# Adapters inside two attentions, and the second attention opened during the first one's last products

## What was changed

The adapters of batches 0 to 2 are cut into rounds (transpose xa, router lo, down product hd, weights transposed wt and spread wb, up product up, transpose xb), and each round takes a side slot in one of the steps 80 to 124 of the first attention, which has 128. Their layernorms, the two-expert choice, the roots and the GELUs are put between the steps of VectorE and ScalarE. The adapters of batch 3 do the same in the units of the second attention. The second attention's weights are loaded four units before the end of the first, and its first two projections and its first row maxima are issued among the quarters of the last V product and the four tiles of the last output projection. Buffers and PSUM banks are moved to allow for it. The core of the diff:

```diff
+ADAPTER_STEPS = {80: ("xa", 0), 81: ("lo", 0), 82: ("hd", 0), 88: ("wt", 0), 89: ("wb", 0), 90: ("up", 0),
+                 92: ("xa", 1), 93: ("lo", 1), 94: ("hd", 1), 100: ("wt", 1), 106: ("wb", 1), 108: ("up", 1),
+                 109: ("xa", 2), 110: ("lo", 2), 112: ("hd", 2), 117: ("wt", 2), 118: ("wb", 2), 119: ("up", 2),
+                 122: ("xb", 0), 123: ("xb", 1), 124: ("xb", 2)}
+ADAPTER_EARLY = {1: "lo", 4: "wt", 5: "wb", 6: "up", 9: "xb"}
+ADAPTER_LATE = {0: "xa", 1: "hd"}
...
 def side_of(s):
...
+    if s in ADAPTER_STEPS:
+        return *ADAPTER_STEPS[s], 0
...
-        QB, KB, OB = 4, 5, 6
+        QB, KB, OB = 7, T1, (4, 6)
...
-            sp.wait_ge(s["wo_last"], QT)
+            sp.wait_ge(s["pv_done"], UNITS0 - VP)
             for dst, src in ((wq1, a["Wq_slots"]), (wk1, a["Wk_slots"]), (own_group, a["tail_consts"])):
...
+            def adapter_round(kind, c):
+
+                if kind in ("xa", "xb"):
+                    pe.wait_ge(s["ln1_ready" if kind == "xa" else "ln2_ready"], c + 1)
+                    for t in range(QT):
+                        last = tr(ps[:, T1, t * P:(t + 1) * P], xn[:, QT * c + t, :], ident)
+                elif kind == "lo":
+                    pe.wait_ge(s["xa_done"], c + 1)
+                    for t in range(QT):
+                        last = mm(ps[:, T1, t * E:(t + 1) * E], turned_x[:, t * P:(t + 1) * P], wr0[:], start=True, stop=True)
+                elif kind == "hd":
+                    last = mm(ps[:, T1, :], wd[:].rearrange("p e r -> p (e r)"), turned_x, start=True, stop=True)
+                elif kind == "wt":
+                    pe.wait_ge(s["aw_done"], c + 1)
+                    for t in range(QT):
+                        last = tr(ps[0:E, T1, t * P:(t + 1) * P], adapter_wgt[:, t, :], ident)
+                elif kind == "wb":
+                    pe.wait_ge(s["wT_done"], c + 1)
+                    last = mm(ps[:, T1, :], expert_of_row, wT, start=True, stop=True)
+                else:
+                    pe.wait_ge(s["hw_done"], c + 1)
+                    for t in range(QT):
+                        o = ps[:, T1, t * P:(t + 1) * P]
+                        mm(o, hidden[:, t * P:(t + 1) * P], wu[:], start=True, stop=False)
+                        last = mm(o, wT[:, t * P:(t + 1) * P], bu[:], start=False, stop=True)
+                return last
...
-            for c in range(B - 1):
-                transpose_xn(0, c)
-            pe.wait_ge(s["x1_done"], QT)
-            for c in range(B - 1):
-                router(c, wr0, c + 1)
-            transpose_xn(0, B - 1)
-            router(B - 1, wr0, B)
...
-            for c in range(3):
-                adapters_up(c)
-            transpose_xn(1, 0)
-            adapters_up(3)
...
+            def last_outputs(t):
+
+                pe.wait_ge(s["o_done"], UNITS0)
+                for j in range(PAIRS):
+                    last = mm(ps[:, OB[0], t * P:(t + 1) * P], big[:, (UNITS0 - PAIRS + j) % RING, t * P:(t + 1) * P],
+                              wo0[:, j, :], start=(j == 0), stop=(j == PAIRS - 1))
+                last.then_inc(s["wo_last"], 1)
...
             def unit1(u):
...
                 if ahead:
                     max1(z, 0)
+                if u == -1:
+                    last_outputs(3)
+                if u in ADAPTER_EARLY:
+                    kb_free(ADAPTER_EARLY[u], B - 1, 0)
+                    adapter_round(ADAPTER_EARLY[u], B - 1).then_inc(s["side_done"], 1)
                 if next_one:
                     q1_proj(y)
...
+                if u in ADAPTER_LATE:
+                    kb_free(ADAPTER_LATE[u], B - 1, 0)
+                    adapter_round(ADAPTER_LATE[u], B - 1).then_inc(s["side_done"], 1)
...
+            for t in range(STEPS + QT + 1):
+                if t < STEPS:
+                    scores(t)
...
+                if t == STEPS + 1:
+                    pe.wait_ge(s["second_loaded"], 16 * LOADS1)
+                    q1_proj(0)
+                    pe.wait_ge(s["ev1"], STEPS)
+                    kv1_proj(0)
+                if t == STEPS + 2:
+                    q1_proj(1)
+                if t > QT:
+                    pv((t - 1) // QT - 1, (t - 1) % QT)
+                if t == STEPS + 2:
+                    max1(0, 0)
+                    kv1_proj(1)
+                if t == STEPS + 3:
+                    max1(0, 1)
...
+            max1(0, 2)
+            last_outputs(0)
+            max1(0, 3)
+            last_outputs(1)
+            rows1(0)
+            last_outputs(2)
+            for u in range(-1, UNITS1):
                 unit1(u)
...
+            def adapter_gates(c):
+
+                act.wait_ge(s["lg_shifted"], c + 1)
+                af(adapter_routing[1], adapter_routing[0], ACT.Exp).then_inc(s["lg_exp"], 1)
+
+            def adapter_gelu(c):
+
+                act.wait_ge(s["hd_done"], c + 1)
+                af(hidden, hidden, ACT.Gelu_apprx_tanh).then_inc(s["h_gelu"], 1)
...
                 if t < STEPS and rounds_of(t) is not None:
                     high(*rounds_of(t))
...
+                if t in (77, 108, 121):
+                    roots(*{77: (0, 2 * QT), 108: (2 * QT, 3 * QT), 121: (0, 3 * QT)}[t])
+                if ADAPTER_STEPS.get(t - 1, ("", 0))[0] == "lo":
+                    adapter_gates(ADAPTER_STEPS[t - 1][1])
+                if ADAPTER_STEPS.get(t - 1, ("", 0))[0] == "hd":
+                    adapter_gelu(ADAPTER_STEPS[t - 1][1])
...
+                if u in (-1, 7):
+                    roots(NT - QT, NT)
+                if u == 1:
+                    adapter_gates(B - 1)
+                    adapter_gelu(B - 1)
...
+            def adapters_between(t):
+
+                if t in (75, 76, 107):
+                    c = {75: 0, 76: 1, 107: 2}[t]
+                    dve.wait_ge(s["wo_added"], QT * (c + 1))
+                    ln_moments(c, {75: None, 76: (0, 2 * QT), 107: (2 * QT, 3 * QT)}[t])
+                if t in (78, 109):
+                    inverse(*{78: (0, 2 * QT), 109: (2 * QT, 3 * QT)}[t])
+                if t in (78, 79, 109):
+                    ln_apply({78: 0, 79: 1, 109: 2}[t], "ln1_ready")
+                for c, first in enumerate((83, 95, 112)):
+                    if first <= t < first + 6:
+                        adapter_weights(c, t - first + 1)
...
             def unit1(u):
...
+                if u in (2, 3):
+                    for part in range(3 * u - 5, 3 * u - 2):
+                        adapter_weights(B - 1, part)
+                if u == -1:
+                    dve.wait_ge(s["wo_last"], QT)
+                    xb = x[:, NT - QT:NT, :]
+                    tt(xb, xb, ps[:, OB[0], :].rearrange("p (t d) -> p t d", t=QT), ALU.add).then_inc(s["x1_done"], 1)
+                    dve.wait_ge(s["x1_done"], 1)
+                    ln_moments(B - 1, (NT - QT, NT))
...
```

More of the change, by code:

```diff
@@ L188, in build @@
         flat_prob = prob[:].rearrange("p s h k -> p (s h k)")
-        lg, gate, g2, eq, hot, wgt = (flat_prob[:, S + i * NT * E:S + (i + 1) * NT * E].rearrange("p (t e) -> p t e", e=E)
-                                      for i in range(6))
+        routing = [flat_prob[:, S + i * NT * E:S + (i + 1) * NT * E].rearrange("p (t e) -> p t e", e=E) for i in range(6)]
+        wgt = routing[5]
+        turned_x, hidden = kvf[:, 0:S], kvc[:].rearrange("p b c -> p (b c)")[:, 0:S]
+        wT = kvf[0:E, 0:S]
+        adapter_routing = [kvf[:, S + i * QT * E:S + (i + 1) * QT * E].rearrange("p (t e) -> p t e", e=E) for i in range(6)]
+        adapter_wgt = adapter_routing[5]
         red = sb("red", [P, NT])
         wsum = sb("wsum", [P, NT])
+        adapter_red = red[:, 0:QT]
         flat_big = pT[:].rearrange("p s k q -> p (s k q)")
@@ L299, in build @@
                         v_no[r] = (name, v_taken[name])
+        kb_order = []
+        for u in range(-3, UNITS1):
+            if u in ADAPTER_EARLY:
+                kb_order.append((ADAPTER_EARLY[u], B - 1, 0))
+            if u + 3 < UNITS1:
+                kb_order.append(("kv", u + 3, 0))
+            if u in ADAPTER_LATE:
+                kb_order.append((ADAPTER_LATE[u], B - 1, 0))
+            if extra_of(u) is not None:
+                kb_order.append(extra_of(u))
+        for r in kb_order:
+            if r[0] in ("xa", "lo", "hd", "wt", "wb", "up", "xb"):
+                side_no[r] = len(side_no)
         pr_order, side_order = list(pr_no), list(side_no)
@@ L515, in pv @@
                     last.then_inc(s["pv_done"], 1)
[L517 to L563, removed]
@@ L619, in extra_taken, with kb_free @@
                     pe.wait_ge(s["oT_copied"], b + 1)
-                else:
-                    pe.wait_ge(s["x3_done"], b + 1)
+                elif kind == "wo":
+                    pe.wait_ge(s["x3_done"], b + 1)
+                else:
+                    wait_taken(pe, kind, b, half)
+            def kb_free(*r):
+                n = kb_order.index(r)
+                if n > 0:
```

(252 more changed lines are left out.)

242 lines of the change are left out of this document (67 added, 175 removed).

## What the kernel has to compute

```python
# x (4, 512, 128), ctx (4, 154, 128), mask (4, 1, 1, 154), all float32
def xattn0(ctx, xl, ...):                 # 16 heads of 64
    xn, latn = _layernorm(ctx, ln1_w, ln1_b), _layernorm(xl, ln2_w, ln2_b)
    q = latn @ Wq
    k, v = jnp.split(jnp.concatenate([xn, latn], axis=1) @ Wkv, 2, axis=-1)   # 666 keys
    ...
    return softmax(q k^T / 8) v @ Wo

def ffn0(x, Wr, br, Wd, bd, Wu, bu):      # the adapters: 8 experts of rank 16, 2 chosen
    gates = jax.nn.softmax(x @ Wr + br)
    topk_vals, topk_idx = jax.lax.top_k(gates, 2)
    topk_vals = topk_vals / jnp.sum(topk_vals, axis=-1, keepdims=True)
    for e in range(8):
        w = jnp.sum(topk_vals * (topk_idx == e), axis=-1)
        out = out + w[..., None] * (x + gelu(x @ Wd[e] + bd[e]) @ Wu[e] + bu[e])
    return out

def xattn1(query, key, value, mask, ...): # 16 heads of 8, 154 keys, masked softmax, output @ Wo + bo
    ...
def ffn1(x, router_w, w1, v1, w2, bias):  # 8 experts, 352 wide, gated GELU, 2 chosen
    ...

x = x + xattn0(ctx, _layernorm(x))
x = x + ffn0(_layernorm(x))
x = x + xattn1(_layernorm(x), ctx, ctx, mask)
x = x + ffn1(_layernorm(x))
```

## The kernel as it stood

| what | before |
|---|---|
| median of 3 runs | 1153.85 us (1153.25 to 1153.9) |
| the profiled execution's own time, and its span | 1153.61 us, 1151.8 us |
| busy over the span: TensorE, VectorE, ScalarE, GpSimd | 1068.4, 665.9, 588.1, 177.8 us |
| mean granted TensorE clock, share of full speed | 0.966 |
| TensorE busy with the adapters' products (L562 6.4, L569 5.7, L581 6.0, L585 3.6, L590 3.9, L596 12.6, L597 12.7), 676 to 782 us | 50.9 us |
| TensorE busy with the last output projection (L554) | 7.4 us |

### Its profile

One profiled execution on the slowest core, in us unless ns is written; L12 is line 12 of the kernel. 1 busy time (PEld: TensorE's weight loads), 2 busy tenths in 40 slices (PEclk: granted clock), 3 DMA queues, 4 the chain that ended last, 5 costly groups with the idle time before them and its releaser, 6 DMA issues.

```text
span 1151.8 us, 18380 instructions
## 1 busy us (share of the span) xinstructions
PE 1068.4 (93%) x6720; PEld 727.6 (63%) x6720; DVE 665.9 (58%) x1413; ACT 588.1 (51%) x1186; POOL 177.8 (15%) x515
## 2 busy tenths in 40 slices
PE   1899999999999999999999998968887699999998
PEld 1566666666666666666766655644444478888887
DVE  5666666656656566666556647556665565444443
ACT  0466666656666656666566643046665432222222
POOL 4321211112111112111111100024222000000000
PEclk9999999999999999999999997579999799999999
DMA  6000000000000000000000002000000000000001
GB/s 151 1 1 1 1 1 1 2 1 1 1 1 1 1 1 1 1 1 2 1 1 1 1 1 63 1 0 1 1 1 1 1 1 20 19 19 19 19 20 37
DMA packets 22752, 11.49 MB, mean 10 GB/s; under 512 B 7841, under 2 KB 22289, under 8 KB 22673
## 3 DMA queue, kind: packets, MB, share of 16 engines
q1 hardware_dynamic: 19553, 8.86, 3.0%
q10 hardware_dynamic: 3120, 1.57, 0.5%
HBM read 9.38 MB, written 1.05 MB: 9 GB/s over the span
## 4 chain that ended last, share of the span: by engine, by line
PE 86%; DVE 7%; ACT 4%; issue 2%; DMA 1%; POOL 0%; SPq 0%; DVEq 0%; ACTq 0%
PE ps L512 16%; PE ps L473 12%; PE ps L486 11%; PE ps L788 7%; PE ps L494 4%; PE ps L780 4%; PE ps L782 4%; PE ps L781 4%; PE ps L415 2%; PE ps L416 2%; PE ps L417 2%; PE ps L452 2%; PE ps L612 2%; ACT pT L917 2%; PE ps L675 1%
## 5 line engine op out<-in xcount | busy, mean ns | idle before, releaser
L1141 DVE TENSOR_REDUCE nmax<-ps 128x1 f32<-128x666 f32 x256 | 206.0, 846 | 94.6 <-PE ps L473 94.6
L845 ACT ACTIVATE prob<-ps,nmax 128x666 f32<-128x666 f32 x256 | 207.4, 820 | 11.5 <-DVE nmax L1141 11.5
L512 PE MATMUL ps<-pT,v 128*64 128x512 f32 x768 | 192.4, 609 | 0.7 <-DVE big L1160 0.7
L486 PEld LDWEIGHTS ps<-consts,prob 128*128 128x128 f32 x1024 | 110.0, 141 | 107.9 <-ACT prob L845 67.3
L1154 DVE COPY pT<-ps 128x512 f32<-128x512 f32 x128 | 88.6, 692 | 149.3 <-PE ps L486 149.3
L473 PE MATMUL ps<-qk 64*128 64x334 f32 x1536 | 155.6, 334 | 1.2 <-issue 0.8
L861 ACT COPY pT<-ps 128x512 f32<-128x512 f32 x128 | 75.0, 586 | 154.9 <-PE ps L496 154.9
L486 PE MATMUL ps<-consts,prob 128*128 128x128 f32 x1024 | 141.0, 280 | 4.8 <-DVE v L1128 4.6
L473 PEld LDWEIGHTS ps<-qk 64*128 64x128 f32 x1536 | 119.6, 189 | 36.3 <-issue 26.8
L1447 POOL COPY prob_tail<-prob 128x26 f32<-128x26 f32 x256 | 53.1, 207 | 401.0 <-ACT prob L845 401.0
L1005 ACT ACTIVATE pT<-ps 128x512 f32<-128x512 f32 x64 | 38.3, 598 | 132.3 <-PE ps L782 125.9
(11 more groups left out here) (199 smaller groups left out, 1550.8 us busy)
## 6 DMA issues: line engine op xcount, KB each, us to landing
v<-in_L_ffn_w_dram SPq DMA_DIRECT2D x8, 176.0 KB, 2.3
v<-in_L_ffn_v_dram SPq DMA_DIRECT2D x8, 176.0 KB, 2.3
big<-in_L_xattn_Wkv_dram ACTq DMA_DIRECT2D x2, 512.0 KB, 9.7
v<-in_L_ffn_w_dram SPq DMA_DIRECT2D x16, 64.0 KB, 2.3
out_dram<-big SPq DMA_DIRECT2D x4, 256.0 KB, 2.3
x<-in_x_dram SPq DMA_DIRECT2D x1, 768.0 KB, 10.1
big<-in_L_xattn_Wq_dram ACTq DMA_DIRECT2D x1, 512.0 KB, 5.8
wo<-in_L_xattn_Wo_dram SPq DMA_DIRECT2D x1, 512.0 KB
```

Of the source, the lines that this page charges most:

```text
L486: last = tr(ps[:, T0 + h, k * P:(k + 1) * P], prob[:, t % 3, h, k * P:(k + 1) * P], ident)
L512: last = mm(ps[DH0 * h:DH0 * h + DH0, PVB, :], v0[:, u // VP % 2, k, P * (u % VP) + DH0 * h:P * (u % VP) + DH0 * h + DH0], pT[:, u % 2, i, ...
L845: af(prob[:, t % 3, h, :].rearrange("p (c k) -> p c k", c=2), scores_view(h), ACT.Exp, bias=nmax[:, t % 3, h:h + 1], accum_out=den[:, t % ...
L1141: rd(nmax[:, t % 3, h:h + 1], scores_view(h), AX.XY, ALU.max, negate=True).then_inc(s["m_done"], 1)
```

## Forecast, written ahead of the run

The prediction took TensorE to bound the first attention until the last scores, with a serial stage behind it. 62 us saved less 43 of new cost made it 19 to 21 us faster: 1133 us, range 1117 to 1148.

## Timing with the edit

About level: a run takes 0.39% less time than it did.

The changed kernel takes 1149.44 us, median of 6 executions (1146.63 to 1150.17), against 1153.67 us before (1153.04 to 1153.93): ratio 0.9961, 95% interval 0.9948 to 0.9974. That is 4.2 us faster, where 20.7 were forecast. The profiled execution took 1149.83 us, its span is 1147.6 us.

The account below looks back on a forecast made before the run.

Parts of the forecast that it names:

- About 62 us go.: Between the last V product and the second attention's first full unit: 89 us shrink to some 27, saving about 62 us.
- Three batches go into a stage with no idle TensorE: +24 us.: First attention: adapter products of three batches, about 8 us each at full clock, add 24 us of TensorE time.
- Six square roots and GELUs at 1.5 us each: +9.: First attention, ScalarE: each brings two table loads of 1283 ns among the exponentials, counted 1.5 us each, adding 9 us.
- VectorE's pieces are cut to about the idle 2 us of a step: +1.: First attention, VectorE: inserted pieces about fit the idle 2 us of a step, adding 1 us.
- strongest way to the other side: Inserted VectorE chains delay row maxima, some 18 us showing per batch for four batches: about 1175 us; slower given 0.07.
- The fourth batch falls into units of about 8 us, part hides: +9.: Second attention: the fourth batch, its moments, routing chain and three table switches partly hide in handover-bound units, adding 9 us.

## Afterwards

### Why the prediction was wrong

The forecast was 1133 us, in a range of 1117 to 1148, with 62 us given back between the two attentions less 43 us of new cost. The kernel takes 1149.44 us, against 1153.67 before. The direction held; what the change gives was right (64.0 us), and what it costs was too small by 18 us (43 forecast, 39.4 and 22.0 measured): 13 of them lie in the second attention, where 9 us were forecast and 22.0 measured.

**Main cause.** The work that was taken out of the serial stage costs nearly as much where it was put. The last V product starts 39.4 us later than before; 2.0 us of it are the opening's own first products and 1.4 us a lag that is there ahead of the first adapter round, so 36.0 are left, where the forecast had 34. The twelve units between the second attention's fourth and sixteenth query projection take 22.0 us longer (102.9 before, 124.9 after). Against that stand 64.0 us saved between the V product and the fourth query projection (89.2 to 25.2). With the adapters of batches 0 to 2 left out of the first attention, the V product starts 36.2 us earlier (33.3 without the lag ahead of the adapters); with batch 3's adapter left out of the second, the twelve units take 16.0 us less. With the adapters left in their new places and only the interleaving undone, the kernel takes 1158.73 us and is 0.4% slower than before the change (interval 0.25 to 0.6). The kernel before took 1154.48 us beside it, so without the interleaving the change loses about 4 us, and interleaving the opening gains 9 (1158.73 less 1149.44); the difference is about the measured gain. The interleaving without the moved adapters was not run.

**"About 62 us go."** Right: 64.0 us. Also right was the new distance from the V product to the first full unit, 27 us forecast and 25.2 measured (27.2 from the opening's own first products on).

**"Three batches go into a stage with no idle TensorE: +24 us."** Right in mechanism and nearly in size: their products are busy 26.3 us in the first attention, 8.8 for a batch. Four batches took 50.9 us in the serial stage, mostly at the half clock, so the move makes a product cheaper; but its new stage had no gap for it, since TensorE idled only 1.1 us in the 302 us before the V product.

**"Six square roots and GELUs at 1.5 us each: +9."** Right in size, partly by luck. With the square roots and GELUs replaced by copies, so that no table is switched, the V product starts 11.5 us earlier, 9.8 us without the lag ahead of the adapters, 1.6 us for each of the six. ScalarE is idle for a third of the stage on average, but the two loads stand in one step and push the next exponentials: TensorE's 4.2 us of waits for them go with the loads. Another 3.4 us are two stretches of 3.4 us at the half clock, which go too and which the forecast did not have; the rest is not assigned. The trace has each load at 1283 ns; the load begins about 10 ns after the instruction ahead of it ends, and the next function starts about 10 ns after the load. The Trainium skill (ScalarE: Activation LUTs, "What ACT_TABLE_LOAD costs") gives the same 1283 ns and adds a drain of about 1380 ns to each switch to a different set. The trace agrees on the load and has no room for the drain, so the measurement decides.

**"VectorE's pieces are cut to about the idle 2 us of a step: +1."** Small, as forecast, though not that small: in the first attention TensorE waits 2.8 us for VectorE ahead of projections and transposes, where it did not before. The wait stays when no table is switched and is gone when the adapters of batches 0 to 2 are left out. So the forecast's strongest way to the other side, 18 us of VectorE's chains for each batch, did not happen in the first attention. The time given for it does not follow from its terms either: four times 18 is 72 us, 10 more than the 62, which makes about 1164 us alone and about 1206 with the other 42 us of cost, not 1175.

**"The fourth batch falls into units of about 8 us, part hides: +9."** This step failed: the stretch grew by 22.0 us, 16.0 of them the adapter of this batch. TensorE was busy 85.1 of 103 us there before the change, so I took the other 18 us for room. They are waits between engines in a chain (9.3 us of them for ScalarE in twelve waits, 6.1 for VectorE in eighteen), and a round put into the chain makes it longer: without batch 3's adapter the same units take 108.9 us instead of 124.9, 9.7 us of that TensorE's busy time and the rest its waits. Had the 18 us been room, the adapter would have filled them; with it TensorE idles 25.8 us there, without it 19.4. The forecast had the table switches in this term; copies in their place took nothing off these units (124.7 us).

**What the forecast had not seen.** In the first unit GpSimd adds the output bias to three batches just as VectorE applies batch 3's layernorm, and the four applications take 3.77 us instead of 1.12. They still take 3.86 us with batch 3's adapter left out, so this belongs to the 6 us that the adapter does not explain. With the additions moved three to five units later the twelve units take 120.6 us instead of 124.9 (746.1 to 866.7), though the falls of the clock in these units also differ between the two traces. The clock after the opening may be the last part: 0.82 in the first 24.6 us behind the fourth query projection, against 0.96 in the kernel before. How much of the 22 us is due to it alone was not isolated.

### What to carry to other kernels

Work moved out of a serial stage into a stage that TensorE fills costs its full TensorE time there; count it, since only the waits of the serial stage and its lower clock are saved, not the products (50.9 us for four batches at mostly half the clock before, 26.3 us for three after). In a stage where no engine is full, look at whether its idle time is slack or the waits of a chain: added rounds lengthen a chain, here by 16 us for one batch. When a change has two parts, price each alone: here the interleaving earned 9 us, and the change without it lost 4.

### What the runs showed of the hardware

Additions on GpSimd held up VectorE. Four TENSOR_SCALAR of 128x128 float32 take 3.77 us while GpSimd runs three TENSOR_TENSOR of 128x512, and 1.12 us once those are moved. One of the moved additions then meets a TENSOR_TENSOR of 128x32 on VectorE, which takes 1.12 us there and 0.19 otherwise. GpSimd's additions did not get longer: 3.70 us for the three together, 1.26 to 1.28 each once moved. The Trainium skill (Advanced Engine Details and Errata, "Mode Summary") says: "The second Vector SBUF port is shared with GPSIMD, so GPSIMD instructions and 2p Vector instructions will interfere/block eachother". On VectorE's side the trace agrees with it; 2p stands there for two read ports, and no run here shows whether these instructions used them.

Between 380 us and the last V product TensorE's clock fell to its half level, 1.2 GHz, twice, for 3.4 us each, with TensorE busy all through; these are the changed kernel's stages there:

```profile
509.40:512.80 3.40, 3.40 (x10) 0.92 (x7) 0.88 (x2) 0.00 (x0) 0.00 (x0) 0.51 0.00 0
676.70:680.10 3.40, 3.40 (x14) 2.23 (x11) 0.67 (x2) 0.59 (x1) 0.00 (x0) 0.50 0.00 0
```

Ahead of the first, TensorE had been busy 4.32 us from 495 to 500 and without a gap from 500 to 509.4; ahead of the second, 4.20 us from 660 to 665, 4.87 from 665 to 670 and without a gap from there. Neither fall is there in the kernel before, nor with the adapters of batches 0 to 2 left out, nor with the table switches left out (clock 1.00 in all three from 380 us to the V product). With batch 3's adapter left out there are two again, at 507 us and at 613 us (0.50 from 507.1 to 510.4 and from 612.9 to 616.3), and at the same places with only the interleaving undone (0.52 and 0.53). What sets them off was not settled.
